# First attention: the row maximum subtracted in a pass of its own, one exponential over all heads, row sums on VectorE, and new step orders

### Which function is being tuned?

```python
h = relu(layernorm(x))
x = x + L0(h, adj)          # x is (128 graphs, 128 nodes, 128), adj (128, 128, 128)

def L0(feats, adj):         # 8 heads, fc_w is (128, 8*128)
    feat_proj = (feats @ fc_w + fc_b).reshape(bs, n, 8, 128).transpose(0, 2, 1, 3)
    logits = (feat_proj @ q_w + q_b) + swapaxes(feat_proj @ k_w + k_b, -1, -2)
    masked = leaky_relu(logits + (1 - adj) * -1e9, 0.01)
    attn = softmax(masked, axis=-1)
    out = (attn @ feat_proj).transpose(0, 2, 1, 3).reshape(bs, n, 8 * 128)
    return sigmoid(out @ fp_w + fp_b + feats)
...
x = x + L1(h, adj)          # one-head attention
x = x + L2(h, adj)          # aggregation and a two-layer MLP
x = x + L3(h, adj)          # five rounds of message passing, each a GRU cell
```

### Which lines change?

A new step SB, on GpSimd or VectorE, adds (or subtracts) the negated row maximum for four heads at a time, in place in prob. ScalarE's E is then one Exp over 128x1024, without bias or row sum, and VectorE's E sums the rows of the 8 heads with a tensor_reduce ahead of the reciprocal. The order lists of all four engines are new, with other banks on TensorE. By count over the lists: of the 32 SB halves 25 are GpSimd's and 7 VectorE's; NM is 30 GpSimd and 2 VectorE before, 26 and 6 after; LK is 11 ScalarE and 5 VectorE before, 15 and 1 after; the U copies are 15 ScalarE and 17 VectorE before, 30 and 2 after; the PT copies 14 and 18 before, 26 and 6 after; the mask step AM is 3 GpSimd and 1 VectorE before, all 4 VectorE after; KB is 6 GpSimd and 2 VectorE before, all 8 GpSimd after.

```diff
@@ ORDER (cut to the first steps of each engine) @@
     "scalar": """
-        PX PF PK:0 LA:0,0 PQ HT:0,0 PG:0 PG:1 PB KQ:0 PL:0 LA:0,1 PO U:0,0 U:0,1 PL:1 HT:0,1 LA:0,2 LK:0 PW:0 PW:1
-        U:1,0 U:1,1 PS PW:2 U:2,0 E:0 E:1 KQ:1 HT:0,2 E:2 PW:3 LK:3 KQ:2 E:3 U:3,0 PT:2,0 PT:2,1 E:4 LK:5 PW:4 E:5
+        PX LA:0,0 HT:0,0 PF PB PQ PG:0 KQ:0 PG:1 LA:0,1 PO HT:0,1 U:0,0 LK:0 U:0,1 U:1,0 LK:1 KQ:1 E:0 U:2,0 U:1,1 PW:0 LK:2
+        U:2,1 E:1 PW:1 PT:0,0 PT:0,1 LA:0,2 LK:3 U:3,0 E:2 PT:1,1 PT:1,0 PW:2 HT:0,2 U:3,1 LK:4 E:3 PT:2,1 LK:5 PT:2,0 KQ:2
...
     "vector": """
-        LN:0,0 AL:0 AM:0 PK:1 LN:0,1 HT:0,0 PQ LN:0,2 PG:0 PG:1 KQ:0 KB:0,0 KB:0,1 S:0 S:1 PE PW:0 LN:0,3 SM:0 SM:1 PS
-        LK:1 HT:0,1 S:2 S:3 E:0 SM:2 SM:3 LK:2 U:2,1 ADJ:0 KQ:1 E:1 HT:0,2 PW:1 PT:0,0 PW:2 PT:0,1 E:2 PW:3 S:4 O:0
+        LN:0,0 PK:1 PK:0 AM:0 HT:0,0 PQ LN:0,1 AL:0 PG:0 AM:1 KQ:0 PG:1 LN:0,2 PE S:0 HT:0,1 SM:0 S:1 S:2 SM:1 KQ:1 SB:1,1 E:0
+        ADJ:0 SM:2 NM:0,1 S:3 E:1 SB:2,1 SM:3 S:4 SB:2,0 PW:0 O:0 PW:1 E:2 ADJ:1 PW:2 SM:4 HT:0,2 S:5 O:1 E:3 SM:5 LN:0,3
...
     "gpsimd": """
-        PC LN:0,0 LN:0,1 LN:0,2 XB:0 XB:1 LN:0,3 PL:0 PL:1 AM:1 NM:0,0 NM:0,1 KB:1,0 KB:1,1 NM:1,0 NM:1,1 NM:2,0
+        PC LN:0,0 LN:0,1 KB:0,0 KB:0,1 XB:0 LN:0,2 SB:0,1 SB:0,0 SB:1,0 KB:1,1 KB:1,0 NM:0,0 XB:1 NM:1,0 NM:1,1 SB:3,1 SB:3,0
...
@@ -314,14 +311,15 @@
         x_half = signal("x_half")
         s_ready, s_masked = signal("s_ready"), signal("s_masked")
         s_leaky, s_negmax = shared("s_leaky", "LK"), signal("s_negmax")
-        exps, row_inv, prob_normed = signal("exps"), signal("row_inv"), shared("prob_normed", "NM")
+        s_shifted, exps, row_sums = shared("s_shifted", "SB"), signal("exps"), signal("row_sums")
+        row_inv, prob_normed = signal("row_inv"), shared("prob_normed", "NM")
         probT_ready, probT_kept = signal("probT_ready"), shared("probT_kept", "PT")
         u_ready, u_kept = signal("u_ready"), shared("u_kept", "U")
         o_ready, y_ready = signal("o_ready"), signal("y_ready")
         y_tanh, x1_ready = signal("y_tanh"), signal("x1_ready")
 
         e_ready, e_masked = signal("e_ready"), signal("e_masked")
-        e_leaky, e_negmax = signal("e_leaky"), signal("e_negmax")
+        e_leaky_and_negmax = signal("e_leaky_and_negmax")
         exps1, row_inv1 = signal("exps1"), signal("row_inv1")
         prob1T_ready, prob1T_kept = signal("prob1T_ready"), signal("prob1T_kept")
         v_ready, v_kept = signal("v_ready"), signal("v_kept")
@@ -913,13 +911,10 @@
                             .then_inc(s_leaky.sem("scalar"), 1)
                     elif kind == "E":
                         b = st[1]
-                        act.wait_ge(*s_negmax.at(b))
-                        act.wait_ge(*s_leaky.at(b))
-                        sign = 1.0 if ("LK", b) in scalar_order else -1.0
-                        for h in range(HEADS):
-                            a.activation(prob[:, b % RP, cols(h)], prob[:, b % RP, cols(h)], ACT.Exp, scale=sign,
-                                         bias=negmax[:, b % RP, h:h + 1], accum_out=rowsum[:, b % RP, h:h + 1])\
-                                .then_inc(exps.sem, 1)
+                        act.wait_ge(*s_shifted.at(b, 0))
+                        act.wait_ge(*s_shifted.at(b, 1))
+                        a.activation(prob[:, b % RP, :], prob[:, b % RP, :], ACT.Exp,
+                                     scale=1.0 if ("LK", b) in scalar_order else -1.0).then_inc(exps.sem, 1)
                     elif kind == "PT":
                         b, half = st[1:]
                         act.wait_ge(*probT_ready.at(2 * b + half))
@@ -1128,6 +1123,16 @@
                         p.tensor_tensor(four(h0b[:, g % 2, :]), four(hn[0][:, g % RHN[0], :]),
                                         l0_bias[:, :].unsqueeze(1).broadcast_to([128, GB, D]), ALU.add)\
                             .then_inc(h0_biased.sem, 1)
+                    elif kind == "SB":
+
+                        b, half = st[1:]
+                        c = slice(half * 4 * N, (half + 1) * 4 * N)
+                        pool.wait_ge(*s_negmax.at(b))
+                        pool.wait_ge(*s_leaky.at(b))
+                        p.tensor_tensor(four(prob[:, b % RP, c]), four(prob[:, b % RP, c]),
+                                        negmax[:, b % RP, 4 * half:4 * half + 4].unsqueeze(2).broadcast_to([128, 4, N]),
+                                        ALU.add if ("LK", b) in scalar_order else ALU.subtract)\
+                            .then_inc(s_shifted.sem("gpsimd"), 1)
                     elif kind == "NM":
                         b, half = st[1:]
                         c = slice(half * 4 * N, (half + 1) * 4 * N)
@@ -1324,7 +1329,8 @@
                             dve.wait_ge(*s_leaky.at(b - RT))
                         dve.wait_ge(*s_ready.at(2 * b + 1))
                         if b >= RP:
-                            dve.wait_ge(*exps.at(HEADS * (b - RP) + HEADS - 1))
+                            dve.wait_ge(*s_shifted.at(b - RP, 0))
+                            dve.wait_ge(*s_shifted.at(b - RP, 1))
                         for h in range(HEADS):
                             last = v.tensor_tensor_reduce(logit[:, b % RT, cols(h)], two_banks(st)[:, cols(h)],
                                                           l0_mask[:, g % 2, cols(j)], -1.0, 3e38, ALU.add, ALU.min,
@@ -1344,9 +1350,22 @@
                             dve.wait_ge(*probT_ready.at(2 * (b - RP) + 1))
                         v.scalar_tensor_tensor(prob[:, b % RP, :], t, 0.01, t, ALU.mult, ALU.min)\
                             .then_inc(s_leaky.sem("vector"), 1)
+                    elif kind == "SB":
+
+                        b, half = st[1:]
+                        c = slice(half * 4 * N, (half + 1) * 4 * N)
+                        dve.wait_ge(*s_negmax.at(b))
+                        dve.wait_ge(*s_leaky.at(b))
+                        v.tensor_tensor(four(prob[:, b % RP, c]), four(prob[:, b % RP, c]),
+                                        negmax[:, b % RP, 4 * half:4 * half + 4].unsqueeze(2).broadcast_to([128, 4, N]),
+                                        ALU.add if ("LK", b) in scalar_order else ALU.subtract)\
+                            .then_inc(s_shifted.sem("vector"), 1)
                     elif kind == "E":
                         b = st[1]
-                        dve.wait_ge(*exps.at(HEADS * b + HEADS - 1))
+                        dve.wait_ge(*exps.at(b))
+                        v.tensor_reduce(rowsum[:, b % RP, :], prob[:, b % RP, :].rearrange("p (h j) -> p h j", h=HEADS),
+                                        AX.X, ALU.add).then_inc(row_sums.sem, 1)
+                        dve.wait_ge(*row_sums.at(b))
                         if b >= RP:
                             dve.wait_ge(*prob_normed.at(b - RP, 0))
                             dve.wait_ge(*prob_normed.at(b - RP, 1))
@@ -1395,9 +1414,9 @@
                             dve.wait_ge(*exps1.at(GB * (g - 1) + GB - 1))
                         v.tensor_tensor(t, bank_of(st)[:, :], l1_mask[:, g, :], ALU.add).then_inc(e_masked.sem, 1)
                         dve.wait_ge(*e_masked.at(g))
-                        v.scalar_tensor_tensor(t, t, 0.2, t, ALU.mult, ALU.max).then_inc(e_leaky.sem, 1)
-                        dve.wait_ge(*e_leaky.at(g))
-                        v.tensor_reduce(negmax1[:, :], four(t), AX.X, ALU.max, negate=True).then_inc(e_negmax.sem, 1)
+                        v.scalar_tensor_tensor(t, t, 0.2, t, ALU.mult, ALU.max).then_inc(e_leaky_and_negmax.sem, 1)
+                        dve.wait_ge(*e_leaky_and_negmax.at(2 * g))
+                        v.tensor_reduce(negmax1[:, :], four(t), AX.X, ALU.max, negate=True).then_inc(e_leaky_and_negmax.sem, 1)
                     elif kind == "E1":
                         g = st[1]
                         dve.wait_ge(*exps1.at(GB * g + GB - 1))

```

More of the change, by code:

```diff
@@ L111 @@
     "tensor": """
[L112 to L126, removed]
@@ L127 @@
-        GU:14@3 GH:15@6 GR:15@4 GU:15@2 GI:15@3 GR:16@6 GI:16@7 T:17@3 GH:16@6 GH:17@2 AG:17@4 XT:0@3 GU:16@6 GU:17@7
-        T:18@6 GR:17@4 AG:18@5 GI:17@6 T:19@4 GH:18@0 GR:18@2 AG:19@1 GU:18@7 GI:18@6 AG:20@1 GH:19@0 GR:19@7 GR:20@6
-        GH:20@1 GI:19@7 GI:20@2 GU:19@6 GU:20@3 XT:1@2 PH:3@7 XT:2@3 XT:3@2 XT:4@7
+        PH:0@0 PH:1@4 PB@2 PH:2@1 HT:0,0@6 PQ:0@1 PQ:1 PG:0@3 KQ:0@6 PG:1@2 PO@5 S:0@3,4 HT:0,1@2 U:0@5,0 S:1@6,7 U:1@1,4
+        S:2@2,3 KQ:1@5 PW:0@6 U:2@7,0 S:3@1,2 ADJ:0@3 PW:1@5 U:3@4,7 PT:0@3,0 S:4@1,2 O:0@0 HT:0,2@3 PT:1@2,1 PW:2@4 ADJ:1@5
@@ new lines @@
+        PS@6 S:5@1,2 O:1@0 PT:2@3,7 KQ:2@4 S:6@1,2 U:4@7,3 PT:3@0,5 O:2@7 S:7@1,2 ADJ:2@3 O:3@0 PW:3@6 U:5@5,1 PT:4@7,5
+        ADJ:3@3 U:6@2,0 S:8@6,7 O:4@4 PT:5@1,3 U:7@2,0 S:9@4,5 PW:4@7 HT:0,3@3 O:5@1 HT:1,0@4 S:10@2,3 PT:6@5,1 KQ:3@7 D1:0@1
+        PT:7@0,4 V1:0@3 S:11@6,7 O:6@2 O:7@4 PT1:0@5 U:8@7,0 PT:8@1,2 O1:0@6 U:9@7,4 S:12@2,3 U:10@1,0 O:8@4 S:13@2,3 PT:9@6,7
```

(28 more changed lines are left out.)

51 lines of the change are left out of this document (24 added, 27 removed).

### Where does the old version spend its time?

The page is one execution under the profiler, slowest core; times in us unless marked ns, Lnnn a source line. Parts: engine busy times, 40 slices in busy tenths (PEclk is TensorE's granted clock), DMA queues, the critical chain, the costliest instruction groups (busy, mean ns, idle before and its releaser), DMA issues.

```text
span 246.0 us, 5690 instructions; the slowest of 8 cores (243.2 to 246.0 us)
## 1 busy us (share of the span) xinstructions
PE 233.3 (95%) x1689; PEld 160.0 (65%) x1689; DVE 215.4 (88%) x734; ACT 202.4 (82%) x546; POOL 128.8 (52%) x149
## 2 busy tenths in 40 slices
...
GB/s 133 238 238 112 3 0 0 4 1 4 0 1 3 0 5 0 0 3 1 4 0 3 0 4 0 0 3 1 0 3 1 3 0 0 3 0 1 3 43 129
DMA packets 9951, 5.82 MB, mean 24 GB/s; under 512 B 321, under 2 KB 9793, under 8 KB 9922
## 3 DMA queue, kind: packets, MB, share of 16 engines
...
...
## 4 chain that ended last, share of the span: by engine, by line
PE 82%; DVE 8%; ACT 4%; issue 3%; POOL 1%; DVEq 0%; ACTq 0%; POOLq 0%
PE banks L512 14%; PE banks L513 14%; PE banks L514 14%; PE banks L657 12%; PE banks L646 5%; PE banks L765 3%; PE banks L524 3%; PE banks L752 3%; DVE logit L1329 2%; PE banks L625 2%; PE banks L699 2%; PE banks L533 1%; PE banks L710 1%; PE banks L589 1%; DVE xw L1513 1%
## 5 line engine op out<-in xcount | busy, mean ns | idle before, releaser
L920 ACT ACTIVATE prob<-prob,negmax 128x128 f32<-128x128 f32 x128 | 49.5, 402 | 0.1
L1135 POOL TENSOR_TENSOR prob<-prob,rowinv 128x512 f32<-128x512 f32 x30 | 34.0, 1153 | 10.2 <-DVE rowinv L1353 10.0
L657 PE MATMUL banks<-u_t,probT 128*128 128x128 f32 x256 | 31.3, 277 | 0.0
L657 PEld LDWEIGHTS banks<-u_t,probT 128*128 128x128 f32 x256 | 30.1, 192 | 1.2 <-DVE probT L1359 0.2
L1329 DVE CUSTOM_DVE_ANT_0 logit<-banks,l_mask_t 128x128 f32<-128x128 f32 x128 | 28.0, 285 | 1.0 <-PE banks L625 1.0
L1183 POOL TENSOR_TENSOR hs_lo<-hs,hs_hi 128x512 f16<-128x512 f32 x10 | 12.5, 1254 | 29.9 <-DVE hs_hi L1507 12.0
L920 ACT ACTIVATION_READ_ACCUMULATOR prob<-prob,negmax 128x1 f32 x128 | 25.8, 202 | 0.0
L512 PE MATMUL banks<-agg_hi_t,wih_hi 128*128 128x512 f16 (+1 forms) x63 | 23.2, 369 | 0.4 <-DVE agg_lo_t L1446 0.4
L512 PE MATMUL banks<-hs_hi,whh_hi 128*128 128x512 f16 (+1 forms) x63 | 23.2, 369 | 0.1
L514 PE MATMUL banks<-hs_hi,whh_lo 128*128 128x512 f16 (+1 forms) x63 | 23.2, 369 | 0.0
L513 PE MATMUL banks<-agg_lo_t,wih_hi 128*128 128x512 f16 (+1 forms) x63 | 23.2, 369 | 0.0
...
## 6 DMA issues: line engine op xcount, KB each, us to landing
...
```

The costliest lines, as they stand in the source:

```text
L657: last = mm(bank_of(st)[:, 0:D], probT[:, b % RPT, cols(h)], u_t[:, b % RU, cols(h)], start=(h == 0), stop=(h == HEADS - 1))
L920: a.activation(prob[:, b % RP, cols(h)], prob[:, b % RP, cols(h)], ACT.Exp, scale=sign, bias=negmax[:, b % RP, h:h + 1], accum_out=rowsum[ ...
L1135: p.tensor_tensor(four(prob[:, b % RP, c]), four(prob[:, b % RP, c]), rowinv[:, b % RP, 4 * half:4 * half + 4].unsqueeze(2) .broadcast_to( ...
```

### How long did it take before?

| what | value |
|---|---|
| time, median of 2 (lowest, highest) | 248.36 us (246.92, 249.81) |
| the profiled execution: its time, its span | 247.99 us, 246.0 us (core 0, the slowest; the others 243.2 to 244.9) |
| granted TensorE clock, mean of each core | 0.982 (core 0), 0.989 to 0.999 (the others) |
| TensorE busy | 233.3 us (95%) |
| VectorE busy | 215.4 us (88%) |
| ScalarE busy | 202.4 us (82%) |
| GpSimd busy | 128.8 us (52%) |
| chain of waits that ended last | TensorE 82%, VectorE 8%, ScalarE 4%, issue 3%, GpSimd 1% |

### What was expected?

The prediction took TensorE's matmuls to bound the first attention, with its work unchanged and the other engines' changes off its path. Only the fill and few gaps after 120 us would give time back: 248.4 - 3 = 245.4 us, range 241 to 250.

### Did it help?

The edit cost 14.4% of the run time.

The changed kernel takes 283.04 us (median of 11 runs, 282.55 to 284.46), the kernel before 247.79 us in the same sessions (median of 10, 245.82 to 249.81). The ratio is 1.144, 95% interval 1.141 to 1.148: 14% slower. The profiled execution of the changed kernel took 282.5 us with a span of 280.7 us, 34.7 us more than the span of before. The forecast was 245.4 us.

The account below looks back on a forecast made before the run.

Parts of the forecast that it names:

- TensorE sets the pace, not ScalarE, busy as both look.: First attention: TensorE, busy all 20.00 us from 60 to 80 us with matmul waiting behind matmul, was claimed to bound it.
- about 5 us more: First attention: VectorE's net added work after copies and Prelus leave, claimed to lie off any stretch of back-to-back matmuls.
- The new durations: First attention: one exponential pass 1.06 us, row sum 1.2 us, GpSimd subtraction 1.15 us; ScalarE 12 us less net.
- Three us won in the fill and after 120 us: Fill (20 to 40 us) and the few gaps after 120 us: expected to give back 3 us.
- re-ordered but not lighter: Last 66 us, the GRU steps: claimed to change in order but not in amount of work.
- The way to the slower side: Nearly full GpSimd delays transposes 0.5 us in half the blocks, giving 253 us; slower by over 2% had chance 0.10.

### Why was the prediction wrong?

**The main cause.** The first attention ends at 156.2 us in place of 131.6, 24.6 us later, because VectorE, which was already full there, has 24.3 us more busy time. Of it only some 4 us is more work: 19.3 us of row sums and 7.4 us of subtractions and normalizations came, 22.5 us of copies and Prelus went. The other 20 us, added up line by line, is VectorE's instructions lasting longer while GpSimd is at work. Shown: with both GpSimd passes over the probabilities, 25 subtractions and 26 normalizations, turned into memsets that only write (0.95 us each, for 1.11 and 1.16), VectorE's busy time fell by 10.4 us, the first attention ended at 144.3 us and the kernel took 269.6 us in place of 283.0. With the row sums cut as well (and 19 steps of the last layer moved back to VectorE) it ended at 134.0 us. So, taken away in this order, GpSimd's reads of the probabilities account for 11.9 of the 24.6 us (a part of it perhaps by the shorter instructions) and the row sums for 10.3. The remaining 10 us or so of holding stands in the traces beside GpSimd's other instructions and, for VectorE's tensor_scalar, beside the memsets too; no run took it away. A second part, 10.1 us, comes behind the first attention and is the new lists' (123.4 to 124.5 us from there to the end in all five kernels with the new lists unaltered there, whatever their operations; 114.4 and 114.5 us in the two with the old lists).

**"TensorE sets the pace, not ScalarE, busy as both look."** This step failed. TensorE was without a gap from 60 to 80 us, but VectorE was busy for 19.80 and ScalarE for 19.63 of those 20 us. From 20 us to the end of the first attention VectorE had 3.9 us free in 111.6. The chain of waits names one engine at a time; it does not say that the others have room. With VectorE's longer work TensorE was busy for only 17.72 of the 20 us from 60 to 80 us and 13.19 of the next 20, so what was added did lie on the path of its matmuls.

**VectorE "about 5 us more", off the path.** The sum of work was right (the runs give 4), its price was not. On an engine with 3.9 us free the 5 us could have cost a few us by themselves (an estimate; no run has them alone), and the sum took every VectorE instruction at the duration that it had before. The trace shows the maximum step, eight columns, at 437 ns for 155, VectorE's normalizations at 958 for 696, the layer norm's at 992 for 344. The mis-sized term is VectorE's: 24.3 us in place of 5. Two slips in the sum are small: 16 row sums at 1.2 us are 19.2 us and not 19.5, and two k_rows steps (1.3 us) that go from VectorE to GpSimd were left out.

**The new durations.** The exponential over 128x1024 takes 1.061 us (forecast 1.06), the row sum 1.207 (1.2), GpSimd's subtraction 1.113 (1.15). ScalarE's work in the first attention fell by 16 us (forecast 12). None of that helped, since ScalarE's free time had no taker.

**Three us won in the fill and after 120 us.** Neither came. VectorE is busy for 19.70 of 20 us from 20 to 40 us, and TensorE works 1.4 us less there than before.

**The end of the kernel "re-ordered but not lighter", so the same.** What follows the first attention is 10.1 us longer with nearly the same work (VectorE 98.6 against 99.8 us, TensorE 797 matmuls against 790). What in the lists costs it stays open. That GpSimd's slower GRU steps do it (12 differences of 1.36 us in the mean, 17 low halves of 1.23) was the guess; moving 19 of them back to VectorE made the end 11 us longer.

**The way to the slower side.** It named GpSimd, held full and late with its passes, at 253 us. GpSimd was at work for only 101.7 of 136.2 us, and its normalizations waited 20.8 us for VectorE's reciprocals (10.0 us before). It cost time by holding up VectorE, not by being full.

**What was not known from the trace of before.** GpSimd's normalizations read the probabilities from SBUF there too, 30 of them, and the maximum step took 155 ns all the same. Which VectorE instruction meets which GpSimd instruction is a matter of the lists: with the new lists and the old exponential the maximum step took 340 ns, with the new operations in the old lists 161.
